# A four-layer conv and attention stack on one core: the second attention layer's last product takes the scan's result by positions, transposed while its first image is normalised, and the first image of the first attention layer is reordered

**Profile.** One profiled execution on the slowest core, in us unless ns is written; L12 is line 12 of the kernel. 1 busy time (PEld: TensorE's weight loads), 2 busy tenths in 40 slices (PEclk: granted clock), 3 DMA queues, 4 the chain that ended last, 5 costly groups with the idle time before them and its releaser, 6 DMA issues.

```text
span 264.3 us, 11024 instructions
## 1 busy us (share of the span) xinstructions
PE 255.1 (97%) x4497; PEld 221.6 (84%) x4497; DVE 172.9 (65%) x655; ACT 94.1 (36%) x225; POOL 70.5 (27%) x106
## 2 busy tenths in 40 slices
PE   8979999999989999999998999999999999999995
PEld 3748887878679999999985888888886999999995
DVE  2796766675777777777788763655567655555553
ACT  2234544545763333333320655537349200000000
POOL 0208300006332222333332030000054532334342
PEclk9999999999999999999999999999999999999999
DMA  6999000000000000000000000000000000002122
GB/s 209 403 396 381 5 0 0 4 0 0 0 6 0 0 0 0 1 0 0 0 0 4 0 0 0 4 0 0 2 0 1 2 0 0 0 20 79 61 78 79
DMA packets 5199, 11.47 MB, mean 43 GB/s; under 512 B 704, under 2 KB 3264, under 8 KB 4672
## 3 DMA queue, kind: packets, MB, share of 16 engines
q1 hardware_dynamic: 4896, 10.76, 10.9%
q10 hardware_dynamic: 288, 0.52, 0.6%
HBM read 9.19 MB, written 2.10 MB: 43 GB/s over the span
## 4 chain that ended last, share of the span: by engine, by line
PE 87%; DVE 6%; DMA 3%; POOL 1%; SPq 1%; issue 1%; ACT 0%; ACTq 0%; POOLq 0%
PE banks L469 45%; PE banks L378 20%; PE banks L443 11%; PE banks L390 5%; DMA x<-in_x 3%; DVE st L646 2%; PE banks L413 2%; PE banks L398 1%; PE banks L430 1%; POOL rstd L1015 1%; PE banks L321 1%; DVE mx L748 0%; DVE shifted L742 0%; PE banks L345 0%; ACT inb L583 0%
## 5 line engine op out<-in xcount | busy, mean ns | idle before, releaser
L469 PE MATMUL banks<-state,wc 128*64 128x64 f32 x3840 | 121.8, 224 | 1.9 <-DVE state L881 1.2
L469 PEld LDWEIGHTS banks<-state,wc 128*64 128x64 f32 x3840 | 117.1, 138 | 6.9 <-ACT banks L598 1.3
L378 PE MATMUL banks<-xn,w 128*128 128x256 f32 x256 | 61.0, 384 | 0.0
L378 PEld LDWEIGHTS banks<-xn,w 128*128 128x128 f32 x256 | 46.6, 190 | 6.9 <-issue 1.3
L859 DVE SCALAR_TENSOR_TENSOR state<-banks,negb,inb 128x64 f32<-128x64 f32 x116 | 29.3, 282 | 24.0 <-PE banks L469 23.9
L1015 POOL TENSOR_TENSOR rstd<-gvar,mhalf 128x2 f32<-128x2 f32 (+1 forms) x12 | 15.5, 1302 | 108.5 <-DVE gvar L720 104.4
L876 DVE SCALAR_TENSOR_TENSOR sloped<-banks,par,share 128x64 f32<-128x64 f32 x116 | 27.4, 278 | 15.1 <-PE banks L469 14.6
L881 DVE SCALAR_TENSOR_TENSOR state<-sloped,bent,banks 128x64 f32<-128x64 f32 x112 | 25.9, 273 | 0.0
L598 ACT COPY banks<-inb 128x256 f32 (+1 forms) x29 | 10.9, 376 | 37.1 <-DVE state L881 34.9
L533 ACT ACTIVATE e<-banks,par 64x256 f32<-64x256 f32 x16 | 7.5, 468 | 39.1 <-PE banks L390 38.9
L321 PE MATMUL banks<-zeros 128*128 128x512 bf16 x59 | 17.1, 427 | 1.2 <-DVE zeros L981 1.2
(11 more groups left out here) (114 smaller groups left out, 232.8 us busy)
## 6 DMA issues: line engine op xcount, KB each, us to landing
w<-in_w SPq DMA_DIRECT2D x2, 1024.0 KB, 11.6
xT<-in_xT SPq DMA_DIRECT2D x4, 512.0 KB, 11.6
wc<-in_wc SPq DMA_DIRECT2D x2, 1024.0 KB, 16.9
result<-xh SPq DMA_DIRECT2D x15, 128.0 KB, 1.8
x<-in_x SPq DMA_DIRECT2D x3, 512.0 KB, 8.4
x<-in_x ACTq DMA_DIRECT2D x1, 256.0 KB, 4.4
x<-in_x SPq DMA_DIRECT2D x1, 256.0 KB, 4.2
w<-in_w ACTq DMA_DIRECT2D x1, 256.0 KB, 4.8
```

The source lines that it names most:

```text
L378: mm = nc.tensor.matmul(bank[2 + m // 2][:, m % 2 * POS:(m % 2 + 1) * POS], w3[l][:, k, m * P:(m + 1) * P], xn_s[:, k], start=(k == 0), st ...
L469: mm = nc.tensor.matmul(bank[K * h + m][c:c + TILE, 0:COLS], wc[l][:, k, m * P + c:m * P + c + TILE], state[:, h, k], start=first and not ...
```

**Starting point.**

| what | value |
|---|---|
| median of 3 runs | 266.9 us (266.33 to 267.23) |
| the profiled execution's own time | 266.12 us |
| span of its profile | 264.3 us |
| PE busy | 255.1 us, 97% of the span |
| DVE busy | 172.9 us, 65% |
| ACT busy | 94.1 us, 36% |
| POOL busy | 70.5 us, 27% |
| granted clock of PE | 1.0 of full speed |
| chain that ended last | PE 87%, DVE 6%, DMA 3% |

**Reference program.**

```python
def attention(x, w1, b1, w2, b2, w3, b3, alpha):      # layers 0 and 2; per image 512 channels x 256 positions
    e1 = relu(w1 @ x + b1); e2 = relu(w2 @ x + b2)     # 64 x 256 each
    assembly = relu(w3 @ x + b3)                       # 512 x 256
    attn = softmax(e1.T @ e2, axis=-1)                 # 256 x 256
    return alpha[0] * einsum("cj,ij->ci", x, attn) + assembly

def scan(x):        # layers 1 and 3: along one axis of the image, forward over 16 strips and back
    ...             # new = act(W @ previous + b) + x_t, act = prelu (layer 1) or relu (layer 3)

x = x + attention(_gn(x), ...)   # layer 0; _gn: group norm, 32 groups of 16 channels, per image
x = x + scan(_gn(x), ...)        # layer 1
x = x + attention(_gn(x), ...)   # layer 2
x = x + scan(_gn(x), ...)        # layer 3
return x                          # (4, 512, 16, 16) f32
```

**Modification.** In layer 2 the last product now takes the scan's result itself, not the normalised one, by positions: eight groups of four transposes (`turn`) read `xw` into banks 0 to 3, 6, 7, 4 and 6, in the place of the products of zeros around the group statistics of layer 2's first image, and ACT alone copies all eight to `xT`, whose contents of layer 0 are no longer needed. The per-image transposes, their two copies and `xnT` are gone. The normalisation moves behind the product, as in layer 0: the output adds the product times 1/std, and the input plus a shift (`shifted`, four DVE instructions per image) takes the place of the plain input in the residual. `xw` is laid out by image and no longer by strip, so the scan of layer 1 now reads and adds its strips in runs of 16 elements. In both attention layers the wait for the previous image's output moves behind the big product, one of the second chunk's four products is run ahead of the scores in layer 2 too, and the first image's `shifted` is computed after the softmax. In layer 0 the statistics of the last image move behind the first image's maximum, and the two small products on the statistics move back. The counts of products of zeros change.

```diff
-WARM_STATS = [13, 4, 9, 4]
-WARM_MEANS = [1, 1, 3, 1]
-WARM_VARIANCES = [7, 5, 6, 5]
+WARM_STATS = [13, 5, 0, 5]
+WARM_MEANS = [1, 1, 0, 1]
+WARM_VARIANCES = [7, 6, 4, 7]
...
-        xw = sb("xw", [P, T, K, COLS])
+        xw = sb("xw", [P, N, K, POS])
...
-        xnT = sb("xnT", [P, PC, C])
...
-        image_rows = {0: xw, 2: xh}
+
+        strips = {1: xw.rearrange("p n k (t j) -> p t k n j", j=T), 3: xh.rearrange("p t k (n j) -> p t k n j", n=N)}
+
+
+        def by_image(v):
+            return v.rearrange("p k (n j) -> p k n j", n=N)
...
-            return xw.rearrange("p w k (n h) -> p n k w h", n=N)[:, n]
+            return xw.rearrange("p n k (w h) -> p n k w h", h=T)[:, n]
...
-            return image_rows[l].rearrange("p t k (n j) -> p n k t j", n=N)[:, n]
+            return strips[l + 1].rearrange("p t k n j -> p n k t j")[:, n]
...
+        turns = [(pc, n) for pc in reversed(range(PC)) for n in range(N)]
+
+        def turn_bank(g):
+            return bank[(0, 1, 2, 3, 6, 7, 4, 6)[g]]
...
                     if not first:
-                        pe.wait_ge(s.x_done, n * K)
-                    if l == 2:
-                        for pc in range(PC):
-                            for k in range(K):
-                                mm = nc.tensor.transpose(bank[6 + pc][:, k * P:(k + 1) * P],
-                                                         xn[h][:, k, pc * P:(pc + 1) * P], ident[:])
-                            mm.then_inc(s.xnT_mm, 1)
+                        pe.wait_ge(s.r_ready, n * K)
                     if first:
                         if l == 0:
                             pe.wait_ge(s_w3[l], 16)
                         else:
                             pe.wait_ge(s_signed3, K)
-
-                    ahead = 1 if l == 0 else 0
+                    if first and l == 2:
+                        pe.wait_ge(s.xT_copied, 2 * N)
+
+                    ahead = 1
                     relu_branch(xn[h], 0, False)
                     relu_branch(xn[h], 1, False, range(ahead))
                     pe.wait_ge(s.e_ready, (n + 1) * 4)
...
                     mm.then_inc(s.s_mm, 1)
-                    if first:
+                    if first and l == 2:
                         group_means(l, 1)
                     if last:
                         group_means(l + 1, 0)
                     relu_branch(xn[h], 1, True, range(ahead, K))
-                    if first:
+                    if first and l == 2:
                         group_variances(l, 1)
                     if last:
                         group_variances(l + 1, 0)
                     relu_branch(xn[h], 2, False)
+                    if first and l == 0:
+                        group_means(l, 1)
                     relu_branch(xn[h], 3, False, range(ahead))
                     pe.wait_ge(s.p_ready, (n + 1) * PC)
...
                         mm.then_inc(s.pt_mm, 1)
+                    if first and l == 0:
+                        group_variances(l, 1)
                     relu_branch(xn[h], 3, True, range(ahead, K))
                     if l == 0:
                         pe.wait_ge(s_xT[n], 16)
-                    else:
-                        pe.wait_ge(s.xnT_copied, (n + 1) * PC)
 
                     pe.wait_ge(s.pt_copied, (n + 1) * PC)
-                    by_position = xT[:, n] if l == 0 else xnT
+                    if not first:
+                        pe.wait_ge(s.x_done, n * K)
+                    by_position = xT[:, n]
                     for m in range(K):
                         for jc in range(PC):
                             mm = nc.tensor.matmul(o_bank(m),
                                                   by_position[:, jc, m * P:(m + 1) * P], probT[:, jc],
                                                   start=(jc == 0), stop=(jc == PC - 1))
                         mm.then_inc(s.o_mm, 1)
-                        if m == 1:
-                            pe.wait_ge(s.r_ready, (n + 1) * K)
-
-                if l == 0:
-                    for n in range(N):
-                        image(n, n % 2, first=n == 0, last=n == N - 1)
-                else:
-                    images(pe, image)
+
+                for n in range(N):
+                    image(n, n % 2, first=n == 0, last=n == N - 1)
+
+
+            def turn(gs):
+                s = att[2]
+                for g in gs:
+                    pc, n = turns[g]
+                    if pc == 1:
+                        pe.wait_ge(scan[1].taken, T + T // 2)
+                    else:
+                        pe.wait_ge(scan[1].taken, 2 * T - 2)
+                        pe.wait_ge(scan[1].result, K)
+                    if g == 7:
+                        pe.wait_ge(s.xT_copied, 5)
+                    for k in range(K):
+                        mm = nc.tensor.transpose(turn_bank(g)[:, k * P:(k + 1) * P],
+                                                 xw[:, n, k, pc * P:(pc + 1) * P], ident[:])
+                    mm.then_inc(s.xT_mm, 1)
...
             def critical_norm(l, r):
+                if l == 2:
+                    turn(range(0, 4))
+                    group_means(l, r)
+                    turn(range(4, 6))
+                    group_variances(l, r)
+                    turn(range(6, 8))
+                    pe.wait_ge(att[2].xT_copied, 4)
+                    keep_warm(WARM_VARIANCES[l], WARM_BANK[l])
+                    return
+                if l:
+                    pe.wait_ge(att[l - 1].r_ready, N * K)
                 keep_warm(WARM_STATS[l], WARM_BANK[l])
...
-                    if l == 2:
-                        act.wait_ge(s.xnT_mm, n * PC + 1)
-                        nc.scalar.copy(xnT[:, 0], bank[6]).then_inc(s.xnT_copied, 1)
...
             prelu_inputs()
+            for g, (pc, n) in enumerate(turns):
+                act.wait_ge(att[2].xT_mm, g + 1)
+                nc.scalar.copy(xT[:, n, pc], turn_bank(g)).then_inc(att[2].xT_copied, 1)
...
             def image_stats(l, n):
                 for k in range(K):
                     if l == 0:
+                        if n and k == 0:
+                            dve.wait_ge(s_x[n], 16)
...
                 def image(n, h, first=False, last=False):
-                    if l == 0:
-
-                        dve.wait_ge(s_shift, 1 if first else 2)
+
+
+                    def shifted_input():
+                        dve.wait_ge(s_shift, (1 if first else 2) + l)
                         for m in range(K):
-                            nc.vector.tensor_scalar(shifted[:, m], x0[:, n, m], shift[:, bass.ds(n * K + m, 1)],
-                                                    sign[:, 0:1], ALU.add, ALU.mult).then_inc(s.shifted, 1)
-                    if l == 2:
-                        dve.wait_ge(s.xnT_mm, n * PC + 2)
-                        nc.vector.tensor_copy(xnT[:, 1], bank[7]).then_inc(s.xnT_copied, 1)
+                            moved = shift[:, bass.ds(n * K + m, 1)]
+                            if l == 0:
+                                nc.vector.tensor_scalar(shifted[:, m], x0[:, n, m], moved, sign[:, 0:1],
+                                                        ALU.add, ALU.mult).then_inc(s.shifted, 1)
+                            else:
+                                nc.vector.tensor_scalar(in_order(l, shifted[:, m]), image_in(l, n)[:, m],
+                                                        sign[:, 0:1], moved, ALU.mult, ALU.add)\
+                                    .then_inc(s.shifted, 1)
+
+                    if not first:
+                        shifted_input()
                     dve.wait_ge(s.s_mm, n + 1)
                     nc.vector.reduce_max(mx[:], scores.rearrange("p (c j) -> p c j", c=PC), AX_X)\
                         .then_inc(s.chain, 1)
                     dve.wait_ge(s.chain, n * 2 + 1)
                     nc.vector.tensor_scalar(nmx[:], mx[:], -1.0, None, ALU.mult).then_inc(s.nmx_ready, 1)
-                    if first:
+                    if first and l == 0:
+                        image_stats(l, N - 1)
+                    if first and l == 2:
                         set_variances(l, 1)
                     if last:
...
                             .then_inc(s.p_ready, 1)
+                    if first and l == 0:
+                        set_variances(l, 1)
                     if first:
                         variances(l, 1)
+                        shifted_input()
                     if last:
                         variances(l + 1, 0)
...
                     def add_residual(m):
                         dve.wait_ge(s.r_ready, n * K + m + 1)
-                        dst, r, x = rx[:, m], rel[:, m], image_in(l, n)[:, m]
-                        if l == 2:
-                            dst, r = by_rows(l, dst), r.rearrange("p (w h) -> p w h", h=T)
+                        dve.wait_ge(s.shifted, n * K + m + 1)
                         if l == 0:
```

(140 more changed lines are left out.)

3 lines of the change are left out of this document (1 added, 2 removed).

**Predicted.** PE was taken to bound the kernel in both places, layers 2 and 0. Gains of 3.2 us (layer 2) and 0.8 (layer 0), less 0.2 given back, made 3.8 us, so 263.1 us, range 261.9 to 264.6.

**Outcome.** Faster: a run takes 1.6% less time than it did.

The changed kernel takes 262.77 us (median of 4 runs, 262.56 to 263.03) against 267.06 us before (4 runs, 266.33 to 267.69). The ratio is 0.9841, with a 95% interval of 0.9813 to 0.9868. The profiled executions took 262.56 and 266.12 us, and their spans are 260.8 and 264.3 us, so the two traces lie 3.5 us apart, and the medians 4.3 us.

What follows compares the result with a forecast made beforehand.

Steps and rivals of the forecast that it cites:

- its term for layer 2: Layer 2: transposes leave all four images; 0.87 us gained in each of images 2 to 4, 0.6 in the first, 3.2 us.
- its term for layer 0: Layer 0, first image: maximum moves up 2 us, last product starts at about 21.6 and not 22.34 us, 0.8 us gained.
- the wait named for it: Layer 2, first image: four shifted inputs (1.36 us) delay DVE's copy of the transposed probabilities, so PE waits some 0.3 us.
- What was forecast as given back: Layer 2's three-operand output: seven zero products before layer 3 end a little after the state is ready, 0.2 us lost.
- The strongest way to the other side: Layer 1's scan: 16-element runs slow POOL's additions to 2.5 us, adding 5 us, about 268.0 us; slower given 0.03.

**Why the prediction was right, and where its parts were not.**

**The time.** The forecast was 263.1 us, a gain of 3.8 us; measured were 262.77 us and a gain of 4.3 us in the medians, 3.5 us between the traces. That the sum lies between the two is partly luck: its term for layer 2 was 0.4 us too high, and its term for layer 0 came out at the forecast size only with a gain that was not forecast. The main cause is the one named: 32 transposes left the path of layer 2's four images, where PE never rests, and went to a stretch where PE ran zeros. With eight transposes per image put back into the changed kernel, and nothing else changed, the span went from 260.8 to 264.2 us and layer 2 from 55.30 to 58.79 us, 3.49 us. In the place they moved to they cost nothing: the first product of layer 2 came 5.35 us after the scan, and 5.45 before.

**The size of that term for the first and the last image was wrong, and so was the wait named for it.** Forecast were 0.87 us for each of images 2 to 4 and 0.6 for the first, 3.2 us in all. Images 2 and 3 gained 0.88 and 0.87. The first and the last gained 0.50 and 0.52, 2.77 in all. The prediction let PE wait 0.3 us in the first image for DVE's copy of the transposed probabilities. PE waited earlier, for DVE's sum of the group variances. The change runs one product of the big branch ahead of the scores, so one product fewer, 0.43 us, stands between the scores and the small product on the variances, and DVE's chain of maximum, mean and deviations takes longer than what is left. That cost 0.36 us in each of the two images: with the transposes put back they took 15.28 and 15.05 us, where the kernel before took 14.92 and 14.69. With the variance product moved behind one more product, the last image fell from 14.17 to 13.80 us and the span from 260.8 to 259.9. The predicted wait for the copy does exist in the first image, but it stood behind the other one: it showed itself, 0.35 us at the weight load, only when the first was taken away.

**Layer 0 gained the forecast 0.8 us, half of it for a reason that was not forecast, so that term was right by luck.** The step was that the earlier maximum lets the last product of the first image start at 21.6 and not 22.34 us, 0.8 us earlier. It started at 21.87 us, 0.47 earlier by that row (0.63 on the chain of waits), and ended 0.40 us earlier. DVE's copy of the transposed probabilities ended 0.1 us later than forecast, and the product took 3.69 us behind a pause of 1.40, where its row before had 3.62 and its share of the chain 3.45. The other 0.44 us came almost wholly in images 2 and 3, from moving the wait for the relu results out of the last product to the next image, which the prediction left out. In those images ACT normalises the next image before it evicts the last two chunks, and PE's weight load stood still for 0.31 us in the middle of the product. With that wait alone put back into the changed kernel, images 2 and 3 went from 13.36 to 13.54 us in layer 0 and from 13.36 to 13.65 in layer 2, and the span from 260.8 to 261.7 us. In layer 2 before, the same wait had cost nothing. There one product more, 0.43 us, stood between the transposes of the probabilities and the last product, and the relu results ended 1.42 us after that product's row began; with the wait put back they ended 1.86 us after it. So the move of that one product would have cost 0.29 us an image had the wait stayed. No run put the product itself back.

**The wait for the previous image's output** moved too, from ahead of the transposes to ahead of the last product. The prediction gave it no price. With the transposes put back together with this wait the span was 265.3 us, without it 264.2. By the length of layer 2, 59.62 and 58.79 us, the old place of the wait would have cost the new kernel 0.83 us in the third and fourth image. DVE's last addition came too late for it there, because the relu results ended 0.44 us later beside the last product, for the same moved product, and the four three-operand additions took 0.24 us longer together.

**What was forecast as given back** was 0.2 us ahead of layer 3. From the end of layer 2's last product to the first one of layer 3 it took 3.86 us before and 4.03 after, 0.17 us. DVE's final additions take 0.47 us each and not 0.41, but after the change the chain of waits runs on PE alone here, and the first product of layer 3, at 201.72 us, stood right behind seven products of zeros that began at 200.20 us and took 1.53.

**The strongest way to the other side**, POOL's additions of layer 1's scan growing past the scan's step because of the runs of 16 elements, did not come: 739 ns and not 733, with a step of 2.17 us around them.

**What stays open** is why the medians lie 4.3 us apart and the traces 3.5. The traced execution of the kernel before took 266.12 us, less than any of its timed ones. Its old first image makes every execution wait for the landing of all of x, and the changed kernel with that old order put back spread over 0.95 us in 4 runs and in its trace did wait for x, starting the second image at 26.51 us; kernels with the new order spread over 0.25 to 0.62 us. That points to the loads. The granted clock divides the executions in the same way: four timed ones of the kernel before, 267.69 to 268.20 us, and the slowest of the changed kernel with the old order, 264.42 us, had a mean of 0.993 or 0.994, and none of the 32 of kernels with the new order had less than 0.999. But other executions of the kernel before took up to 267.77 us at 1.0, and a second trace of it took 266.29 us, again without a late load. So neither the loads nor the clock is shown as the reason.

**What to carry to other kernels.**

Work that a saturated engine does once per tile, and that depends only on data of the stage before, was free here where that engine had run products of zeros; count it by its chain time per tile, and check that its copies end before their banks are wanted. When work leaves such a path, look at every small product whose input another engine computes meanwhile: the same shortening that gains in the middle tiles turns into a wait in the first and last. A wait in the middle of a product stream cost 0.18 to 0.29 us an image here, a fifth to a third of the transposes removed from one, so put it where its result is first needed, and price such moves as terms of their own.

**What the runs showed that was not expected.**

A wait of 0.31 to 0.42 us at the weight load, for results that nobody needed before the next image, showed up in no row of products in the traces; only the rows of the weight loads and the product's 3.63 us on the chain in place of 3.45 gave it away. On the chain of waits a product stream that starts out of a pause took about 0.2 us longer than in an unbroken row: 3.69 and not 3.45 us for 16 instructions, 1.06 and not 0.87 us for eight transposes. Most of that is how rows overlap: in an unbroken row the first product starts while the one before still ends, and the rows of the timeline are 3.69 and 3.62 us long, and 1.06 and 1.04. On the chain the time is lost all the same.
